# One query-term product written into the logits' PSUM bank by ScalarE, GpSimd's adds taken out, key-side sums reading PSUM

## The chip, the cores and the metric

The kernel runs on one core of a Trainium2 chip. The metric is the time of one execution on the device, in microseconds (us). A core has five engines that run side by side and wait for each other by semaphores: TensorE (PE in the profile; PEld are its weight loads), VectorE (DVE), ScalarE (ACT), GpSimd (POOL) and SyncE (SP), which issues DMAs. SBUF is the working memory, PSUM the eight banks of 128 partitions x 512 fp32 values into which PE writes.

## The reference

One transformer layer with adaptive layer norms: attention with composed heads, then a mixture of experts. The change touches the attention alone, in which 16 heads are mixed before and after the softmax, for 2 batches of 512 tokens. Cut to that:

```python
def _cross_head_proj(inputs, qw1, qw2, kw1, kw2, qdd, kdd):
    h_q = jnp.einsum('bnts,btin->btsi', inputs, qw1)
    out = inputs + jnp.einsum('btsi,btin->bnts', h_q, qw2)
    h_k = jnp.einsum('bnts,bsin->btsi', inputs, kw1)
    out = out + jnp.einsum('btsi,bsin->bnts', h_k, kw2)
    out = out + inputs * jnp.transpose(qdd, (0, 2, 1))[:, :, :, None]
    out = out + inputs * jnp.transpose(kdd, (0, 2, 1))[:, :, None, :]
    return out
logits = jnp.einsum('bnth,bnsh->bnts', q, k)
logits = _cross_head_proj(logits, pre_qw1, pre_qw2, pre_kw1, pre_kw2, pre_qdd, pre_kdd)
logits = jnp.where(mask, logits, jnp.finfo(jnp.float32).min)
probs = jax.nn.softmax(logits, axis=-1)
probs = _cross_head_proj(probs, post_qw1, post_qw2, post_kw1, post_kw2, post_qdd, post_kdd)
o = jnp.einsum('bnts,bnsh->bnth', probs, v)
```

The index i has two values (R = 2): h_q and h_k are two [t, s] planes each, shared by all 16 heads. For a head, the query term is `HQ[0] * w[t, 0] + HQ[1] * w[t, 1]` with a weight for each row t.

## The kernel before, in words

The program is written by hand for each engine, with explicit semaphores. After the projections, a loop over the two batches b first makes the shared planes HQ (copied from PSUM by ScalarE) and HK (copied by VectorE, line 944, from matmuls of line 1271), and then runs the head loop: 4 groups g of 4 heads m, and for each head 4 tiles of 128 query rows. A step k of a group is tile t = k % 4 of head m = k // 4. With the causal mask tile t needs 128*(t+1) key columns, so the four tiles of a head have 128, 256, 384 and 512 columns.

Each engine walks through the steps in its own order (the functions `step`), some parts lagging by several steps: transposes by 6 (T_LAG), key sums by 7 (K_LAG), values by 8 (V_LAG). Software lag and semaphores alone set the order; each engine's queue is first in, first out.

- ScalarE, step k: `product(k + 2)` writes HQ[0]*w to YT[t] (line 682) and HQ[1]*w to ZT[t] (line 683), both in SBUF; `weights(k - 1)` (line 712) waits for VectorE's reciprocal; `transposed(k - 6)` (line 720) copies the transposed probabilities from bank 4 or 5 to PT; `exponential(k)` (line 701) waits for VectorE's read of the logits; once per head `key_product` (lines 694 and 695) makes the key term of tile 0's keys.
- GpSimd, step k: `term(k)` adds ZT to YT (line 498); `key_sum` adds the two key products (line 505) into KZ; `diagonals` (line 483) and `sum_diagonal` (line 529) make diagonal matrices with weights.
- PE, step k: `logits(k)` accumulates in bank k % 4 the product of queries and keys (line 1303), the key term through KZ (line 1308) and through diagonals (line 1312), and the mask (line 1313); `transposes(k - 6)` (line 1323) writes the normalized transposed probabilities to bank 4 or 5; `values(k - 8)` (line 1338) multiplies PT with V in 32 columns. An fp32 matmul shows as two instructions in the trace.
- VectorE, step k: the reciprocal of the row sums (line 969); `logits(k)` reads the bank, adds YT and takes the row minimum, in one instruction (line 960, shown as CUSTOM_DVE_ANT_0); `key_sums(k - 7)` adds PT times a weight to Hk, twice (line 989); `query_sums(k - 1)` adds the probabilities times a weight to Hp, twice (line 979); every eighth step `own_outputs` (lines 998 and 999).

Bank k % 4 is free for logits(k) when VectorE has read logits(k - 4) (`logit_read`). Banks 4 and 5 are free for transposes(k) when ScalarE has copied transposes(k - 2) (`pt_ready`); that copy itself waits for VectorE's key_sums two steps before it (`hk_added`), as they read the PT buffer that it overwrites. PE's logits of tile 0 wait for the key term (`kz_ready`).

Of the kernel before, what the change touches and what calls it, by code (L numbers as in the profile page):

```python
# [11 lines left out]
P = 128  # L12
F32 = mybir.dt.float32
BF16 = mybir.dt.bfloat16
ALU = mybir.AluOpType
# [30 lines left out]
def adaln_layer(nc, x, w_qkv, w_oT, dw1, qkw, dd_w, router_w, gate_w, up_w, down_w,  # L46
# [23 lines left out]
    with ExitStack() as ctx:  # L70
# [41 lines left out]
        def part(*shape):  # L112
# [124 lines left out]
        own_read, sums_clear, term_ready, rsum_ready, w1r_ready, rd_ready, hk_added, kz_prod, kz_ready = (  # L237
            sem(n) for n in ("own_read", "sums_clear", "term_ready", "rsum_ready", "w1r_ready", "rd_ready", "hk_added", "kz_prod", "kz_ready"))
# [173 lines left out]
        def _(pool):  # L412
# [35 lines left out]
            with pool.Fori(0, B) as b:  # L448
# [42 lines left out]
                def step(g, k, last):  # L491
                    def term(k):

                        t, m = at(k)
                        y = YT[t][:, 0:P * (t + 1)]
                        pool.wait_ge(prod_ready, (b * G + g) * STEPS + (k + 1))
                        pool.sem_inc(pool_step, 1)
                        pool.tensor_tensor(y, y, ZT[t][:, 0:P * (t + 1)], ALU.add).then_inc(term_ready, 1)

# [31 lines left out]
                    if k < STEPS or not last:  # L531
                        term(k)
# [42 lines left out]
        def _(act):  # L575
# [68 lines left out]
            with act.Fori(0, B) as b:  # L644
# [26 lines left out]

                def step(g, k, last):
                    base = (b * G + g) * STEPS

                    def product(k):

                        t, m = at(k)
                        if k % 8 == 0:
                            act.wait_ge(w2_ready, (b * G + g) * 2 + (k // 8 + 1))

                        act.wait_ge(logit_read, base + (k - 3 + C_LOGIT))
                        act.activation(YT[t][:, 0:P * (t + 1)], HQ[:, 0, TRI[t]:TRI[t + 1]], ACT.Copy, scale=Wq2[:, t, 0, m:m + 1])  # L682
                        act.activation(ZT[t][:, 0:P * (t + 1)], HQ[:, 1, TRI[t]:TRI[t + 1]], ACT.Copy,
                                       scale=Wq2[:, t, 1, m:m + 1]).then_inc(prod_ready, 1)
# [29 lines left out]
                    def transposed(k):  # L714
# [4 lines left out]
                        act.wait_ge(hk_added, base + (k - 1 + C_HP))  # L719
# [72 lines left out]
        def _(dve):  # L792
# [104 lines left out]
            with dve.Fori(0, B) as b:  # L897
# [50 lines left out]
                def step(g, k, last):  # L948
                    base = (b * G + g) * STEPS

                    def logits(k):
# [3 lines left out]
                        dve.wait_ge(term_ready, base + (k + 1))  # L955

# [3 lines left out]
                        dve.tensor_tensor_reduce(out=XH[m % 2][:, TRI[t]:TRI[t + 1]], in0=bank[k % 4][:, 0:P * (t + 1)], in1=YT[t][:, 0:P * (t + 1)],  # L960
# [21 lines left out]
                    def key_sums(k):  # L982
# [4 lines left out]
                        for r in range(R):  # L987
                            hk = Hk[:, r, TRK[s]:TRK[s + 1]]
                            ins = dve.scalar_tensor_tensor(hk, PT[:, k % 2, 0:P * (TI - s)], weight(b, s, 3, r, g * 4 + (m + k // STEPS * 4)), hk, ALU.mult, ALU.add)  # L989
# [166 lines left out]
        def _(pe):  # L1156
# [76 lines left out]
            with pe.Fori(0, B) as b:  # L1233
# [50 lines left out]
                pe.sem_inc(pe_step, 1)  # L1284
                def step(g, k, last):
                    base = (b * G + g) * STEPS

                    def logits(k):
# [8 lines left out]
                        if t < SUMMED:  # L1297
                            pe.wait_ge(kz_ready, (b * G + g) * 4 * SUMMED + (k // TI * SUMMED + (t + 1 + SUMMED)))

                        pe.wait_ge(logit_read, base + (k - 3 + C_LOGIT))  # L1300
# [4 lines left out]
                                  start=True, stop=False, tile_position=(row, 0))  # L1305

                        for s in range(min(SUMMED, t + 1)):
                            pe.matmul(bk[:, s * P:(s + 1) * P], KZ[m % 2][s][:, P * (t - s):P * (t - s + 1)], ident[:, :], start=False, stop=False)  # L1308
                        for s in range(SUMMED, t + 1):
                            for r in range(R):  # L1310
                                off = TRK[s] + P * (t - s)
                                pe.matmul(bk[:, s * P:(s + 1) * P], HK[:, r, off:off + P], DG[:, p, s, r, j, :], start=False, stop=False)  # L1312
                        pe.matmul(bk[:, t * P:(t + 1) * P], ident_b[:, :], mask_b[:, :], start=False, stop=True).then_inc(logit_mm, 1)

                    def transposes(k):
# [5 lines left out]
                        pe.wait_ge(pt_ready, base + (k - 1 + C_E))  # L1321
# [216 lines left out]
```

## Time and profile before

| | |
|---|---|
| median of 3 runs | 803.74 us (803.68 to 807.79) |
| the profiled execution: span | 799.5 us |
| head loop of batch 0, of batch 1 | 104.4 to 343.1 us, 412.7 to 650.2 us |
| PE, DVE, ACT, POOL busy over the span | 89%, 78%, 50%, 45% |

The span runs from the first to the last instruction of one execution, taken by the hardware profiler; the median is over other executions, and is measured around the program, so some microseconds lie outside the span. An engine is busy while an instruction of it runs, held up or not; matmuls are pipelined, so a busy PE isn't PE at its peak. PEclk, the granted clock, is the share of TensorE's full clock that the chip granted in a stretch. A group of instructions shows its busy time, the mean duration of one in ns, and the idle time of its engine just before them with what ended it ("<-").

### The profile page before, as it was taken

The numbers are of one execution on the slowest core, as the hardware profiler recorded it, in microseconds if no ns is written. First come the engines' busy times: TensorE is split into PE (matmuls) and PEld (weight loads), VectorE is DVE, ScalarE is ACT, GpSimd is POOL, SyncE is SP. The second block draws the span as 40 slices with busy tenths as digits, with TensorE's granted clock in tenths as the row PEclk, the third lists the DMA queues.
The fourth block names the chain that finished last, engine by engine and source line by source line (L and its number), as shares of the span: only waits on it lengthen the run. The fifth ranks groups of instructions, "written<-read, shape, count | busy, mean of one in ns | idle before, by whom it ended". The sixth has DMA issues, their size and how long they took to land.

```text
span 799.5 us, 14860 instructions
## 1 busy us (share of the span) xinstructions
PE 710.7 (89%) x3888; PEld 557.5 (70%) x3889; DVE 621.1 (78%) x1352; ACT 402.2 (50%) x1067; POOL 359.7 (45%) x499
## 2 busy tenths in 40 slices
PE   3999999998989999887899999998999888599990
PEld 1886667887868878765757778887868786555550
DVE  4456869899999999953669999999999954764333
ACT  2446577567666666320557666666665520222320
POOL 1002567566665665300358666666655500332103
PEclk9999999599896969689799888796978869689996
DMA  8000100000000000000032011010000030012313
GB/s 292 34 1 1 28 1 14 14 1 13 13 0 13 13 0 2 1 1 2 9 89 64 2 54 52 0 52 13 6 7 1 1 116 4 1 53 67 80 52 119
DMA packets 20788, 25.73 MB, mean 32 GB/s; under 512 B 3328, under 2 KB 16640, under 8 KB 20736
## 3 DMA queue, kind: packets, MB, share of 16 engines
q1 hardware_dynamic: 19200, 20.92, 8.7%
q0 software_dynamic: 1536, 4.20, 1.9%
q8 instruction: 23, 0.38, 0.2%
q14 instruction: 29, 0.24, 0.1%
HBM read 14.62 MB, written 6.29 MB: 26 GB/s over the span
## 4 chain that ended last, share of the span: by engine, by line
PE 51%; DVE 19%; issue 14%; POOL 6%; ACT 4%; DMA 2%; DVEq 2%; SPq 1%; POOLq 0%; ACTq 0%
DVE early L979 8%; PE bank L1323 6%; PE bank L1303 5%; PE bank L1312 5%; PE bank L1338 5%; DVE late L989 5%; PE bank L1463 4%; PE bank L1308 3%; PE bank L1249 2%; PE bank L1376 2%; PE bank L1381 2%; PE bank L1260 2%; PE bank L1271 2%; PE bank L1192 2%; PE bank L1479 2%
## 5 line engine op out<-in xcount | busy, mean ns | idle before, releaser
L989 DVE SCALAR_TENSOR_TENSOR late<-PT,W,late 128x512 f32<-128x512 f32 (+3 forms) x256 | 217.5, 890 | 4.3 <-ACT PT L720 4.2
L1303 PE MATMUL bank<-KCg,QCg 32*128 32x128 f32 (+3 forms) x256 | 113.8, 527 | 1.8 <-issue 1.8
L1312 PE MATMUL bank<-DG,HK 128*128 128x128 f32 x768 | 114.1, 297 | 0.0
L529 POOL TENSOR_TENSOR RD<-ident,rsum 128x128 f32<-128x128 f32 x128 | 52.5, 410 | 132.9 <-DVE rsum L969 132.9
L712 ACT ACTIVATE w1r<-W,rsum 128x2 f32 x128 | 37.7, 294 | 146.8 <-DVE rsum L969 146.5
L1312 PEld LDWEIGHTS bank<-DG,HK 128*128 128x128 f32 x768 | 106.0, 213 | 0.0
L1338 PEld LDWEIGHTS bank<-VK,PT 128*128 128x128 f32 x640 | 102.3, 235 | 0.0
L1338 PE MATMUL bank<-VK,PT 128*128 (+1 forms) x640 | 100.4, 295 | 0.0
L979 DVE SCALAR_TENSOR_TENSOR early<-late,w1r,early 128x128 f32<-128x128 f32 (+3 forms) x128 | 93.5, 769 | 1.0 <-ACT w1r L712 1.0
L979 DVE SCALAR_TENSOR_TENSOR early<-X,w1r,early 128x128 f32<-128x128 f32 (+3 forms) x128 | 84.4, 698 | 3.7 <-ACT w1r L712 3.7
L1308 PEld LDWEIGHTS bank<-ident,big 128*128 128x128 f32 x256 | 41.7, 205 | 63.9 <-issue 60.2
L1323 PE MATMUL bank<-RD,late 128*128 128x128 f32 x320 | 60.6, 328 | 15.2 <-ACT PT L720 12.4
L1308 PE MATMUL bank<-ident,big 128*128 128x128 f32 x256 | 68.0, 351 | 0.0
L483 POOL TENSOR_TENSOR DG<-ident,Wk 128x512 f32<-128x512 f32 x48 | 66.9, 1397 | 0.2
L720 ACT ACTIVATE PT<-bank 128x512 f32<-128x512 f32 (+3 forms) x128 | 54.1, 423 | 24.1 <-PE bank L1338 13.0
L1323 PE MATMUL bank<-RD,X 128*128 128x128 f32 x320 | 58.6, 321 | 8.5 <-ACT PT L720 8.5
L1323 PEld LDWEIGHTS bank<-RD,late 128*128 128x128 f32 x320 | 49.2, 225 | 20.9 <-ACT PT L720 19.7
L505 POOL TENSOR_TENSOR big<-big,kz_other 128x512 f32<-128x512 f32 x32 | 45.4, 1419 | 38.0 <-ACT kz_other L695 38.0
L459 POOL COPY late<-big 128x256 f32 x8 | 4.3, 534 | 127.6 <-ACT W L623 65.7
L1323 PEld LDWEIGHTS bank<-RD,X 128*128 128x128 f32 x320 | 48.3, 222 | 11.5 <-ACT PT L720 10.4
L682 ACT ACTIVATE Y<-HQ,Wq 128x128 f32<-128x128 f32 (+2 forms) x96 | 51.0, 531 | 0.4 <-ACT HQ L663 0.4
L1303 PEld LDWEIGHTS bank<-KCg,QCg 32*128 32x128 f32 x256 | 41.0, 199 | 9.3 <-issue 4.0
(220 smaller groups left out, 1343.0 us busy)
## 6 DMA issues: line engine op xcount, KB each, us to landing
slots_in<-late SPq DMA_DIRECT2D x1, 2048.0 KB, 12.0
QCg<-QC SPq DMA_DIRECT2D x16, 128.0 KB, 2.2
KCg<-KC SPq DMA_DIRECT2D x16, 128.0 KB, 2.3
big<-in_gate_w SPq DMA_DIRECT2D x8, 256.0 KB, 2.8
big<-in_up_w SPq DMA_DIRECT2D x8, 256.0 KB, 2.9
big<-in_down_w SPq DMA_DIRECT2D x8, 256.0 KB, 4.0
DG<-slots_in POOLq DMA_DIRECT2D x16, 128.0 KB, 2.4
slots_out<-PT SPq DMA_DIRECT2D x16, 128.0 KB, 2.4
```

Source lines behind the costliest of these rows:

```text
L483: pool.tensor_tensor(DG[:, p, s, :, :, :], bc(bc(ident[:, :], 1, 2), 1, R), bc(Wk2[:, s, :, 2 * p:2 * p + 2], 3, P), ALU.mult).then_inc(pa ...
L505: pool.tensor_tensor(z, z, KZ[2][s], ALU.add).then_inc(kz_ready, 1)
L529: pool.tensor_tensor(RD[:, m % 2 * TI + t, :], ident[:, :], rsum[:, t:t + 1].broadcast_to([P, P]), ALU.mult).then_inc(rd_ready, 1)
L682: act.activation(YT[t][:, 0:P * (t + 1)], HQ[:, 0, TRI[t]:TRI[t + 1]], ACT.Copy, scale=Wq2[:, t, 0, m:m + 1])
L720: act.activation(PT[:, k % 2, 0:P * (TI - s)], bank[4 + k % 2][:, 0:P * (TI - s)], ACT.Copy).then_inc(pt_ready, 1)
L979: ins = dve.scalar_tensor_tensor(hp, XH[m % 2][:, TRI[t]:TRI[t + 1]], w1r[:, t, r:r + 1], hp, ALU.mult, ALU.add)
L989: ins = dve.scalar_tensor_tensor(hk, PT[:, k % 2, 0:P * (TI - s)], weight(b, s, 3, r, g * 4 + (m + k // STEPS * 4)), hk, ALU.mult, ALU.add)
L1303: pe.matmul(bk[:, 0:P * (t + 1)], QCg[row:row + 32, P * t:P * (t + 1)], KCg[row:row + 32, 0:P * (t + 1)], start=True, stop=False, tile_pos ...
L1308: pe.matmul(bk[:, s * P:(s + 1) * P], KZ[m % 2][s][:, P * (t - s):P * (t - s + 1)], ident[:, :], start=False, stop=False)
L1312: pe.matmul(bk[:, s * P:(s + 1) * P], HK[:, r, off:off + P], DG[:, p, s, r, j, :], start=False, stop=False)
L1323: mm = pe.matmul(bank[4 + k % 2][:, (t - s) * P:(t - s + 1) * P], XH[m % 2][:, TRI[t] + s * P:TRI[t] + (s + 1) * P], RD[:, m % 2 * TI + t, ...
L1338: mm = pe.matmul(bank[6 + p][:, (t * 2 + j) * 2 * HD:(t * 2 + j + 1) * 2 * HD], PT[:, k % 2, (t - s) * P:(t - s + 1) * P], VK[:, s, bass.d ...
```

## The change

Of the two query-term products, ScalarE now writes the first into the logits' bank (PSUM) instead of YT, and the second to ZT as before. PE's matmuls of line 1303 then accumulate onto it (start=False). VectorE adds ZT as it reads the bank, where it added YT. GpSimd's `term` and its semaphore go. For this, PE's logits(k) waits for `prod_ready` (ScalarE's product(k), which itself waits for `logit_read` as before) instead of `logit_read`. Once per batch, PE first writes the four banks with a matmul of 512 columns each, with start=True, and ScalarE waits for these (`seedable`) ahead of its first product; PE issues them behind its waits for the copies of HQ and HK.

VectorE's key sums read the transposed probabilities in bank 4 or 5 instead of the copy PT (they still wait for `pt_ready`). So PE's transposes(k) now wait for key_sums(k - 2) (`hk_added`) instead of `pt_ready`, and ScalarE's copy to PT no longer waits for `hk_added`.

```diff
@@ -489,14 +489,6 @@
                     diagonals(0, 0, s)
 
                 def step(g, k, last):
-                    def term(k):
-
-                        t, m = at(k)
-                        y = YT[t][:, 0:P * (t + 1)]
-                        pool.wait_ge(prod_ready, (b * G + g) * STEPS + (k + 1))
-                        pool.sem_inc(pool_step, 1)
-                        pool.tensor_tensor(y, y, ZT[t][:, 0:P * (t + 1)], ALU.add).then_inc(term_ready, 1)
-
                     def key_sum(head, s):
 
                         z = KZ[head % 2][s]
@@ -528,8 +520,6 @@
                         pool.wait_ge(rsum_ready, (b * G + g) * STEPS + (k + 1))
                         pool.tensor_tensor(RD[:, m % 2 * TI + t, :], ident[:, :], rsum[:, t:t + 1].broadcast_to([P, P]), ALU.mult).then_inc(rd_ready, 1)
 
-                    if k < STEPS or not last:
-                        term(k)
                     if k == 0:
                         for s in range(SUMMED):
                             key_sum(0, s)
@@ -669,6 +659,8 @@
                         hq(t - 1)
                 act.wait_ge(hq_copied, (b + 1) * 8)
 
+                act.wait_ge(seedable, b + 1)
+
                 def step(g, k, last):
                     base = (b * G + g) * STEPS
 
@@ -679,7 +671,7 @@
                             act.wait_ge(w2_ready, (b * G + g) * 2 + (k // 8 + 1))
 
                         act.wait_ge(logit_read, base + (k - 3 + C_LOGIT))
-                        act.activation(YT[t][:, 0:P * (t + 1)], HQ[:, 0, TRI[t]:TRI[t + 1]], ACT.Copy, scale=Wq2[:, t, 0, m:m + 1])
+                        act.activation(bank[k % 4][:, 0:P * (t + 1)], HQ[:, 0, TRI[t]:TRI[t + 1]], ACT.Copy, scale=Wq2[:, t, 0, m:m + 1])
                         act.activation(ZT[t][:, 0:P * (t + 1)], HQ[:, 1, TRI[t]:TRI[t + 1]], ACT.Copy,
                                        scale=Wq2[:, t, 1, m:m + 1]).then_inc(prod_ready, 1)
 
@@ -716,7 +708,6 @@
                         act.wait_ge(pt_mm, base + (k + 1 + C_PT))
 
                         act.wait_ge(pv_mm, base + (k - 1 + C_E))
-                        act.wait_ge(hk_added, base + (k - 1 + C_HP))
                         act.activation(PT[:, k % 2, 0:P * (TI - s)], bank[4 + k % 2][:, 0:P * (TI - s)], ACT.Copy).then_inc(pt_ready, 1)
 
                     if k == 0:
@@ -952,12 +943,10 @@
 
                         t, m = at(k)
                         dve.wait_ge(logit_mm, base + (k + 1))
-                        dve.wait_ge(term_ready, base + (k + 1))
-
                         dve.wait_ge(pt_mm, base + (k - 7 + C_PT))
                         dve.wait_ge(hp_added, base + (k - 7 + C_HP))
                         dve.sem_inc(dve_step, 1)
-                        dve.tensor_tensor_reduce(out=XH[m % 2][:, TRI[t]:TRI[t + 1]], in0=bank[k % 4][:, 0:P * (t + 1)], in1=YT[t][:, 0:P * (t + 1)],
+                        dve.tensor_tensor_reduce(out=XH[m % 2][:, TRI[t]:TRI[t + 1]], in0=bank[k % 4][:, 0:P * (t + 1)], in1=ZT[t][:, 0:P * (t + 1)],
                                                  scale=1.0, scalar=3e38, op0=ALU.add, op1=ALU.min,
                                                  accum_out=rowmin[:, t:t + 1]).then_inc(logit_read, 1)
 
@@ -986,7 +975,7 @@
                         dve.wait_ge(hk_added, base + (k - 3 + C_HP))
                         for r in range(R):
                             hk = Hk[:, r, TRK[s]:TRK[s + 1]]
-                            ins = dve.scalar_tensor_tensor(hk, PT[:, k % 2, 0:P * (TI - s)], weight(b, s, 3, r, g * 4 + (m + k // STEPS * 4)), hk, ALU.mult, ALU.add)
+                            ins = dve.scalar_tensor_tensor(hk, bank[4 + k % 2][:, 0:P * (TI - s)], weight(b, s, 3, r, g * 4 + (m + k // STEPS * 4)), hk, ALU.mult, ALU.add)
                         ins.then_inc(hk_added, 1)
 
                     def own_outputs(p):
@@ -1282,6 +1271,11 @@
                 pe.wait_ge(hq_copied, (b + 1) * 8)
                 pe.wait_ge(hk_copied, (b + 1) * 8)
                 pe.sem_inc(pe_step, 1)
+
+                for i in range(4):
+                    mm = pe.matmul(bank[i][:, :].rearrange("p (a t) -> p a t", t=P), ident_b[:, :], bc(mask_b[:, :], 1, TI), start=True, stop=True)
+                mm.then_inc(seedable, 1)
+
                 def step(g, k, last):
                     base = (b * G + g) * STEPS
 
@@ -1297,20 +1291,20 @@
                         if t < SUMMED:
                             pe.wait_ge(kz_ready, (b * G + g) * 4 * SUMMED + (k // TI * SUMMED + (t + 1 + SUMMED)))
 
-                        pe.wait_ge(logit_read, base + (k - 3 + C_LOGIT))
+                        pe.wait_ge(prod_ready, base + (k + 1))
                         pe.sem_inc(pe_step, 1)
 
                         pe.matmul(bk[:, 0:P * (t + 1)], QCg[row:row + 32, P * t:P * (t + 1)],
                                   KCg[row:row + 32, 0:P * (t + 1)],
-                                  start=True, stop=False, tile_position=(row, 0))
+                                  start=False, stop=False, tile_position=(row, 0), skip_group_check=True)
 
                         for s in range(min(SUMMED, t + 1)):
-                            pe.matmul(bk[:, s * P:(s + 1) * P], KZ[m % 2][s][:, P * (t - s):P * (t - s + 1)], ident[:, :], start=False, stop=False)
+                            pe.matmul(bk[:, s * P:(s + 1) * P], KZ[m % 2][s][:, P * (t - s):P * (t - s + 1)], ident[:, :], start=False, stop=False, skip_group_check=True)
                         for s in range(SUMMED, t + 1):
                             for r in range(R):
                                 off = TRK[s] + P * (t - s)
-                                pe.matmul(bk[:, s * P:(s + 1) * P], HK[:, r, off:off + P], DG[:, p, s, r, j, :], start=False, stop=False)
-                        pe.matmul(bk[:, t * P:(t + 1) * P], ident_b[:, :], mask_b[:, :], start=False, stop=True).then_inc(logit_mm, 1)
+                                pe.matmul(bk[:, s * P:(s + 1) * P], HK[:, r, off:off + P], DG[:, p, s, r, j, :], start=False, stop=False, skip_group_check=True)
+                        pe.matmul(bk[:, t * P:(t + 1) * P], ident_b[:, :], mask_b[:, :], start=False, stop=True, skip_group_check=True).then_inc(logit_mm, 1)
 
                     def transposes(k):
 
@@ -1318,7 +1312,7 @@
 
                         pe.wait_ge(rd_ready, base + (k - s + TI + C_HP))
 
-                        pe.wait_ge(pt_ready, base + (k - 1 + C_E))
+                        pe.wait_ge(hk_added, base + (k - 1 + C_HP))
                         for t in range(s, TI):
                             mm = pe.matmul(bank[4 + k % 2][:, (t - s) * P:(t - s + 1) * P], XH[m % 2][:, TRI[t] + s * P:TRI[t] + (s + 1) * P],
                                            RD[:, m % 2 * TI + t, :], start=True, stop=True)
```

The first hunk, left out here, only renames the semaphore `term_ready` to `seedable`.

## Rows read from the trace of the kernel before

**Rows 1.** The page: busy time, share of the span and instructions of each engine.

```profile
PE 710.7 (89%) x3888; PEld 557.5 (70%) x3889; DVE 621.1 (78%) x1352; ACT 402.2 (50%) x1067; POOL 359.7 (45%) x499
```

**Rows 2.** Windows, the two head loops: length, busy us (instructions) by engine, clock, DMA share, GB/s.

```profile
104.40:343.10 238.70, 226.18 (x1344) 185.91 (x1344) 223.77 (x464) 149.10 (x408) 146.06 (x197) 0.85 0.03 7
412.70:650.20 237.50, 224.65 (x1344) 184.81 (x1344) 226.34 (x464) 148.79 (x408) 146.08 (x197) 0.85 0.10 28
```

**Rows 3.** Timeline of PE (start, length, operation): first logits matmuls of some heads, loop 0.

```profile
104.44 0.45 PE L1303 MATMUL bank<-KCg,QCg 32*128 32x128 f32 x2 [0.90 <-issue]
...
121.08 0.48 PE L1303 MATMUL bank<-KCg,QCg 32*128 32x128 f32 x2
...
211.66 0.48 PE L1303 MATMUL bank<-KCg,QCg 32*128 32x128 f32 x2
...
223.52 0.48 PE L1303 MATMUL bank<-KCg,QCg 32*128 32x128 f32 x2
...
312.57 0.48 PE L1303 MATMUL bank<-KCg,QCg 32*128 32x128 f32 x2
```

**Rows 4.** Groups: the page's row for line 989; the others by form, 120 to 340 us.

```profile
L989 DVE SCALAR_TENSOR_TENSOR late<-PT,W,late 128x512 f32<-128x512 f32 (+3 forms) x256 | 217.5, 890 | 4.3 <-ACT PT L720 4.2
...
L989 DVE SCALAR_TENSOR_TENSOR late<-PT,W,late 128x512 f32<-128x512 f32 x32 | 36.2, 1170 | 0.3 <-ACT PT L720 0.3
...
L498 POOL TENSOR_TENSOR Y<-Y,hT 128x512 f32<-128x512 f32 x15 | 20.7, 1381 | 0.0
...
L960 DVE CUSTOM_DVE_ANT_0 late<-bank,Y 128x512 f32<-128x512 f32 x8 | 5.5, 686 | 4.4 <-PE bank L1313 4.3
```

**Rows 5.** Groups by form, 331 to 349 us; then line 1116 (duration min/median/max in ns).

```profile
L989 DVE SCALAR_TENSOR_TENSOR late<-PT,W,late 128x512 f32<-128x512 f32 x2 | 1.4, 750 | 0.3 <-ACT PT L720 0.3
...
L1116 DVE SCALAR_TENSOR_TENSOR X<-bank,Y x24: 424/424/426, 705.8 to 777.0; 128x256 f32<-128x256 f32 x24
```

**Rows 6.** Timeline, all engines, ahead of loop 0.

```profile
95.74 0.40 ACT L682 ACTIVATE Y<-HQ,Wq 128x128 f32<-128x128 f32 x1 [0.20 <-ACT HQ L663]
...
96.74 0.49 ACT L683 ACTIVATE late<-HQ,Wq 128x256 f32<-128x256 f32 x1
...
100.18 0.70 ACT L695 ACTIVATE kz_other<-HK,Wk 128x512 f32<-128x512 f32 x1
...
101.06 1.27 POOL L505 TENSOR_TENSOR big<-big,kz_other 128x512 f32<-128x512 f32 x1 [3.92 <-ACT kz_other L695]
...
103.58 0.29 DVE L944 COPY HK<-bank 128x128 f32<-128x128 f32 x1 [0.15 <-PE bank L1271]
```

**Rows 7.** Timeline of PE, and of DVE where it waited for PE.

```profile
210.70 0.89 PE L1323 MATMUL bank<-RD,X 128*128 128x128 f32 x6
...
212.45 0.66 PE L1323 MATMUL bank<-RD,X 128*128 128x128 f32 x4
...
255.56 0.89 PE L1323 MATMUL bank<-RD,late 128*128 128x128 f32 x6
...
255.95 0.69 DVE L960 CUSTOM_DVE_ANT_0 X<-bank,Y 128x512 f32<-128x512 f32 x1 [0.49 <-PE bank L1313]
```

**Rows 8.** Timeline, all engines: the last logits of loop 0 and the end of the drain.

```profile
320.98 1.12 PE L1303 MATMUL bank<-KCg,QCg 32*128 32x512 f32 x2
...
327.91 0.67 DVE L960 CUSTOM_DVE_ANT_0 late<-bank,Y 128x512 f32<-128x512 f32 x1
...
328.51 1.75 DVE L989 SCALAR_TENSOR_TENSOR late<-PT,W,late 128x512 f32<-128x512 f32 x2
...
343.12 1.54 PE L1364 MATMUL bank<-ident,early 128*128 128x128 f32 x6 [0.82 <-DVE O L999]
```

**Rows 9.** Windows of 5 us in the loops.

```profile
220.00:225.00 5.00, 4.71 (x32) 3.55 (x32) 4.91 (x16) 2.60 (x9) 3.25 (x8) 1.00 0.00 0
...
500.00:505.00 5.00, 4.07 (x30) 3.29 (x28) 4.96 (x15) 3.69 (x12) 2.53 (x6) 0.98 0.00 0
505.00:510.00 5.00, 5.00 (x18) 3.79 (x19) 5.00 (x9) 3.05 (x10) 3.12 (x4) 0.50 0.00 0
```

More of the change, by code:

```diff
@@ L236, in adaln_layer @@
         w2_ready, pair_ready, vw_ready = sem("w2_ready"), sem("pair_ready"), sem("vw_ready")
-        own_read, sums_clear, term_ready, rsum_ready, w1r_ready, rd_ready, hk_added, kz_prod, kz_ready = (
-            sem(n) for n in ("own_read", "sums_clear", "term_ready", "rsum_ready", "w1r_ready", "rd_ready", "hk_added", "kz_prod", "kz_ready"))
+        own_read, sums_clear, seedable, rsum_ready, w1r_ready, rd_ready, hk_added, kz_prod, kz_ready = (
+            sem(n) for n in ("own_read", "sums_clear", "seedable", "rsum_ready", "w1r_ready", "rd_ready", "hk_added", "kz_prod", "kz_ready"))
         logit_mm, logit_read, prod_ready = sem("logit_mm"), sem("logit_read"), sem("prod_ready")
```

## The prediction

> **What bounds the kernel now.** I read the page first: PE is busy 89% of the span and DVE 78%, so the averages point at PE [rows 1]. The windows over the two head loops (one per batch, 16 heads each) say otherwise. Each loop lasts about 238 us, 60% of the span together; in it DVE is busy 94%, PE 95%, but at a mean granted clock of 0.85 [rows 2]. Of TensorE's two levels (1.2 and 2.4 GHz), 0.85 means that about 30% of the loop ran at the lower one. So who waits for whom? The starts of the first logits matmul of a head (line 1303, 128 columns) give the pace: from 121.08 to 312.57 thirteen heads pass, 14.73 us each. At the upper level and never waiting, PE takes 11.86 us for a head, from 211.66 to 223.52 [rows 3]. DVE works 223.8 us for 16 heads, 14.0 us each, without a gap worth naming [rows 2]. DVE sets the pace; PE waits for it, its clock falls behind such a wait, and PE then makes up for it at full speed until it waits again.
>
> Why is DVE so slow? The key-side sums (line 989) take 217.5 us for 32 heads, 6.8 us a head, 1.17 us for a 128x512 instruction. The read of the logits (line 960), as wide and with its first input in PSUM, takes 0.69 us while GpSimd works just as much [rows 4]. At the end of a loop, where GpSimd has nothing left, the same key-side instruction takes 0.75 us [rows 5]. An instruction with two SBUF tensors and GpSimd hold each other up; one with a PSUM tensor isn't held up.
>
> **The change part by part.**
> *Key-side sums read the bank.* Their first input moves to PSUM, the operation stays. Line 1116 is this operation with a bank as input: 0.42 us at 256 columns [rows 5]; with 0.69 us at 512 [rows 4] the four widths cost 0.69, 0.56, 0.42 and 0.29 us. Twice each is 3.9 us a head, and about 0.07 us of each of the eight lies over its neighbour (the read from 327.91 lasts 0.67, the key sums start at 328.51) [rows 8]: 3.4 us instead of 6.8. DVE falls from 14.0 to 10.6 us a head.
> *GpSimd's adds go.* Four instructions per head, of 1.38 us at 512 columns [rows 4]; the four forms hold 57 of the 220 us that the view covers, 3.9 us of GpSimd a head. Nothing of the rest gets slower by that; the query-side sums, two SBUF tensors still, are held up less. Bounds for that gain: 0 and 1.4 us a head (what the 128x512 form loses against the uncontended 0.75 us, taken over all forms). DVE then needs 9.2 to 10.6 us a head, less than PE's 11.86. PE becomes the bound.
> *ScalarE writes one product into the bank.* The number of ScalarE's instructions stays. A write to PSUM isn't in the trace; the nearest rows are its writes to SBUF, 0.40 us at 128 columns and 0.49 at 256 [rows 6]. I take them unchanged. ScalarE is busy 149 us per loop, 9.3 us a head [rows 2], so some tenths either way stay off the path.
> *PE's waits.* Matmuls stay the same in number and shape but for four 512-column seeds per loop. logits(k) now waits for ScalarE's product(k), and transposes(k) for key_sums(k-2) on DVE instead of an earlier copy. PE used to run up to three steps ahead of DVE there; now its transposes in step j need DVE's key sums of step j-1, and everything of PE behind them (values, the next logits) is queued behind that wait. It costs at one place per head: after the four-block logits. DVE starts to read 0.39 us after PE has begun its next transposes [rows 7], needs 0.60 for the read and 0.62+0.69 for two 512-column key sums, and some 0.1 to signal and to load weights again: 2.4 us. Up to the waiting transposes PE has 1.75 us of work (210.70 to 212.45) [rows 7]. So PE idles about 0.65 us per head. At the other three steps DVE's share (1.3 to 2.5 us) is shorter than PE's (2.9 us and more). A head costs 11.86+0.65 = 12.5 us.
>
> Against this stands a rule of the Trainium skill (VectorE: DVE Perf Modes, the section on the TRN2 errata): a PSUM source costs VectorE 120 fixed cycles, an SBUF source 58, some 0.065 us more per instruction. By it, an estimate, the two key sums on that path would add 0.13 us a head to the stall, 4 us in all. The rows show the other sign: 0.42 us with the bank [rows 5] lies on the line of the reads, and 0.69 is under 0.75; the sum goes by the rows.
>
> *The start of a loop.* Before, ScalarE made products 0 and 1 and the key product of head 0 while PE still worked on HK. Now all of ScalarE's queue stands behind `seedable`, which PE gives after HK's last copy (103.58+0.29 = 103.87) and four seeds, say 105.6. Then run in a row: products 0 and 1, 1.49 us (95.74 to 97.23); the key product, two of 0.70 with overlap, 1.33 us; GpSimd's sum, 1.45 us from ScalarE's end (100.88) to 102.33 [rows 6]. PE starts at about 109.9 and not at 104.44 [rows 3]: +5.4 us per loop (4 if the seeds cost nothing and the queues overlap, 6.5 if each hand-over takes 0.3 us more). PE is idle over 4 us there, against 0.93 us in the slice behind which its clock fell below [rows 9]. I count one low stretch at the start: half of some 8 us, +4 us (0 to 7).
>
> *The sum.* Head 0's and 1's logits take 16.64 us, PE already at work all the time [rows 3]; then 13 heads at 12.5 are 162.5. Together 179.1 against 208.13 now (104.44 to 312.57): -29. DVE now reads the last logits 6.9 us after their first matmul (320.98 to 327.91) [rows 8]; as a follower it does so after 2.7+0.4 us: -3.8. The drain behind (327.91 to 343.12) [rows 8] is a chain of transposes, copies and sums over both engines; its key sums get cheaper, its waits longer: 0, plus or minus 2. With the start, 9.4, a loop is 23 us shorter; the second loop, 1.2 us shorter now [rows 2], 22. Without further falls of the clock: 803.7-45 = 758. The profiled execution has a span of 799.5 us, 4.2 below the median; the difference is taken to stay.
>
> **TensorE's clock.** It fell behind idle time: in 500 to 505 us PE was busy 4.07 of 5 us and the next 5 us ran at 0.50; in 220 to 225 it was busy 4.71 and stayed at 1.00 [rows 9]. The new stall of 0.65 us a head lies between the two, and near the values' 32-column matmuls, where PE does little. In the windows of 5 us there are nine low stretches of 7 to 20 us inside the two loops, their ends left out; they cost little now, since DVE is behind anyway. With PE as the bound, one of 10 to 14 us costs half its length less the stall, 5.5 us, in full. I expect one or two in each loop, 8 us per loop: 758+17 = 775.
>
> **The rivals.**
> (A) *The clock falls as often as now*, four or five times a loop. For it: the stall comes with every head. Against: it is shorter than the idle time ahead of the falls. 758+2x4.5x5.5 = 807 at worst; with shorter low stretches and stalls that vanish in them 785 to 800. The Trainium skill (TensorE: Matmul & The Clock Gate, on psum-queue depth-cycling) speaks for this one: frequent short idles between groups of matmuls make the clock swing. Chance 0.25.
> (B) *It doesn't fall at all* but at the start: 750 to 762. Chance 0.2.
> (C) *DVE stays the bound*, because key sums with a bank are no cheaper behind `late`, their other SBUF tensor: what is left is GpSimd's lighter load, 0 to 1.4 us a head in 26 heads, against the start's 19 us in both loops: 787 to 823. Against it stands line 960's flat 0.69 us. Chance 0.05.
> (D) *Slower, by lockstep.* Product(k) stands behind exponential(k-3) in ScalarE's queue, which waits for DVE's read, which waits for PE: a ring through three engines. Its tight place is product(3) behind the exponential of tile 0 and the 1.33 us key product: about 3.3 us after DVE's read, while PE's steps of tiles 1 and 2, half of its 11.86 us, lie between. Slack about 2 us. Slower begins where a head costs 13x(h-14.7)+5.6 = 0, h = 14.3, 2.4 us of idle per head more than PE's own work; as that also holds the clock low, I price it at 815 to 840. Chance 0.06.
> (E) *The change does less than it says*: the stall hits two places a head (own_outputs, every second head, and query sums still held up by GpSimd put DVE late at tile 2 as well): 0.5 us more a head, 16 us in all, 775 to 795. Chance 0.1.
>
> **How the numbers follow.** Forecast 775 us (its own range 762 to 788), chance 0.34; B 0.2, A 0.25, E 0.1, C 0.05, D 0.06. From 750 to 798 all but the worst of A and B, C and D is in. About 0.5% (4 us) is what can be told from no change. Faster by more: forecast, B, E and most of A, 0.88. Within: a bit of A and C, 0.06. Slower: D and part of C, 0.06.
>
> **What would show it.** Line 989's 128x512 at 0.69 to 0.75 us; DVE in the loops at 80% or less, most of its idle time put down to PE's mask matmul (line 1313); heads of 12.5 us at the upper level, with PE idle only ahead of line 1323, released by DVE's line 989, once a head; the first line 1303 of a loop 5 us later after HK's last copy. Wrong: idle time ahead of line 1303 put down to ScalarE's line 683 (D), key sums above 0.9 us (C), or more than two low stretches in a loop's middle (A).

## The result, and the profile after

The change makes the kernel slower: 844.98 us (median of 4 runs, 840.29 to 846.32) against 804.14 us (median of 4 runs, 803.68 to 807.79) for the kernel before on the same chip, a ratio of 1.049 with a 95% interval of 1.044 to 1.055. The forecast was 775 us. Some runs are over 1.5% longer than the fastest of their kernel; the ratios leave these out, the medians don't. The profiled execution took 846.32 us, its span 844.7 us. Lines move: the logits matmul is line 1297 now (1303 before), the transposes are 1317 (1323), the mask matmul 1307 (1313), the read of the logits 949 (960), the key-side sums 978 (989), the query-side sums 968 (979), ScalarE's two products 674 and 675 (682 and 683). The kernels of the experiments differ from these by a few lines more.

The page of the changed kernel: busy time by engine, the chain that ended last by engine, and three groups.

```profile
PE 747.6 (89%) x3896; PEld 581.4 (69%) x3897; DVE 503.5 (60%) x1352; ACT 406.4 (48%) x1067; POOL 211.5 (25%) x371
...
PE 74%; DVE 11%; issue 6%; DMA 2%; POOL 2%; ACT 1%; DVEq 1%; SPq 1%; POOLq 0%; ACTq 0%
...
L978 DVE SCALAR_TENSOR_TENSOR late<-bank,W,late 128x512 f32<-128x512 f32 (+3 forms) x256 | 128.5, 544 | 10.6 <-ACT PT L711 10.3
...
L1317 PE MATMUL bank<-RD,X 128*128 128x128 f32 x320 | 61.8, 335 | 12.6 <-DVE late L978 12.6
L1317 PE MATMUL bank<-RD,late 128*128 128x128 f32 x320 | 61.3, 332 | 12.0 <-DVE late L978 11.7
```

Against [rows 1] DVE fell from 621.1 to 503.5 us and POOL from 359.7 to 211.5: the relief that the change aims at is there. Against [rows 4] the key-side sums fell from 217.5 to 128.5 us. But PE is busy 37 us longer with the same matmuls (and eight seeds): the granted clock, mean over the span, fell from 0.87 to 0.84. Its transposes wait 24 us for those key-side sums. The sum of these waits is nothing new; on the page before, the same transposes waited as long, for ScalarE's copy:

```profile
L1323 PE MATMUL bank<-RD,late 128*128 128x128 f32 x320 | 60.6, 328 | 15.2 <-ACT PT L720 12.4
...
L1323 PE MATMUL bank<-RD,X 128*128 128x128 f32 x320 | 58.6, 321 | 8.5 <-ACT PT L720 8.5
```

New are the releaser and the way the waits are spread, as shown below. The groups of the changed kernel by form, 120 to 340 us:

```profile
L978 DVE SCALAR_TENSOR_TENSOR late<-bank,W,late 128x512 f32<-128x512 f32 x28 | 19.7, 744 | 0.0
L978 DVE SCALAR_TENSOR_TENSOR late<-bank,W,late 128x384 f32<-128x384 f32 x28 | 15.9, 611 | 0.0
L978 DVE SCALAR_TENSOR_TENSOR late<-bank,W,late 128x256 f32<-128x256 f32 x28 | 12.2, 478 | 0.1
...
L968 DVE SCALAR_TENSOR_TENSOR early<-X,w1r,early 128x512 f32<-128x512 f32 x16 | 11.3, 745 | 0.5 <-ACT w1r L704 0.5
...
L978 DVE SCALAR_TENSOR_TENSOR late<-bank,W,late 128x128 f32<-128x128 f32 x26 | 7.9, 344 | 0.0
...
L949 DVE CUSTOM_DVE_ANT_0 X<-bank,hT 128x512 f32<-128x512 f32 x8 | 5.5, 692 | 14.8 <-PE bank L1307 14.8
...
L675 ACT ACTIVATE hT<-HQ,Wq 128x512 f32<-128x512 f32 x15 | 10.6, 709 | 0.0
L674 ACT ACTIVATE bank<-HQ,Wq 128x512 f32<-128x512 f32 x15 | 10.1, 675 | 0.0
```

DVE now waits for PE (14.8 us ahead of one form of the read); its 512-column sums take 0.74 to 0.75 us whether they read the bank or SBUF, against 1.17 [rows 4]. The windows of the two loops, from the first logits of head 0 to those of head 15 (columns as in [rows 2]):

```profile
109.79:331.99 222.20, 213.66 (x1194) 171.98 (x1194) 145.03 (x410) 140.07 (x378) 69.17 (x126) 0.81 0.03 8
441.52:667.00 225.48, 216.49 (x1195) 174.30 (x1195) 145.11 (x410) 139.91 (x378) 69.14 (x126) 0.80 0.09 24
```

DVE is busy 65% there, PE 96%, at a granted clock of 0.81 and 0.80. Before, the same way took 208.13 us in loop 0 [rows 3]. The start of loop 0, and one head at the upper level, in the timeline (PE first, then DVE):

```profile
104.11 1.02 PE L1276 MATMUL bank<-mask_b,ident_b 128*128 128x512 bf16 x4 [0.43 <-issue]
109.79 0.64 PE L1297 MATMUL bank<-KCg,QCg 32*128 32x128 f32 x2 [4.66 <-POOL big L497]
...
211.03 0.48 PE L1297 MATMUL bank<-KCg,QCg 32*128 32x128 f32 x2
...
212.62 0.68 PE L1317 MATMUL bank<-RD,late 128*128 128x128 f32 x4 [0.64 <-DVE late L978]
...
223.71 0.48 PE L1297 MATMUL bank<-KCg,QCg 32*128 32x128 f32 x2
...
210.46 0.69 DVE L949 CUSTOM_DVE_ANT_0 X<-bank,hT 128x512 f32<-128x512 f32 x1 [1.58 <-PE bank L1307]
...
211.07 1.41 DVE L978 SCALAR_TENSOR_TENSOR late<-bank,W,late 128x512 f32<-128x512 f32 x2
```

A head takes 223.71-211.03 = 12.68 us where PE alone needs 11.86. DVE reads the logits (210.46 to 211.15), makes two key sums (211.07 to 212.48), and only then do PE's transposes start (212.62), after a stand of 0.64 us. That is the wait that the change moved from ScalarE's copy to VectorE's sums. Windows of 5 us (PE busy, its instructions, granted clock, DMA share, GB/s):

```profile
110.00:115.00 5.00, 5.00 (x16) 0.50 0.00 0
...
225.00:230.00 5.00, 4.69 (x32) 1.00 0.23 52
230.00:235.00 5.00, 5.00 (x37) 1.00 0.00 0
235.00:240.00 5.00, 4.36 (x33) 0.96 0.00 0
240.00:245.00 5.00, 5.00 (x19) 0.50 0.00 0
```

Behind such stands the clock falls to its lower level, again and again. Over the whole span the trace has 24 stretches at it, 276 us together (15 and 208 us before). Between the first logits of head 2 and those of head 15, both loops together, PE stands 24 times, 22 times for about 0.64 us and twice longer (0.78 and 1.32 us). Right behind 13 of the 24 a low stretch begins, behind the other 11 none, and no low stretch there begins anywhere else. Of the 26 head-to-head intervals from head 2 on, 13 take 17.4 to 20.7 us instead of 12.7. In the kernel before PE stood 19 times there (stands over 0.15 us), 17 us in sum against 16 now.

### The profile page after: what moved, and what is told of

The parts are those of the page before. It is cut to its first block, busy times and chain, and to the rows that moved or that the text cites. A ratio compares the mean times of both kernels' runs of the same rounds, so it can differ in the third digit from the quotient of the medians.

```text
span 844.7 us, 14612 instructions
## 1 busy us (share of the span) xinstructions
PE 747.6 (89%) x3896; PEld 581.4 (69%) x3897; DVE 503.5 (60%) x1352; ACT 406.4 (48%) x1067; POOL 211.5 (25%) x371
## 4 chain that ended last, share of the span: by engine, by line
PE 74%; DVE 11%; issue 6%; DMA 2%; POOL 2%; ACT 1%; DVEq 1%; SPq 1%; POOLq 0%; ACTq 0%
PE bank L1306 13%; PE bank L1297 12%; PE bank L1317 10%; PE bank L1332 8%; PE bank L1302 6%; DVE late L978 5%; PE bank L1457 4%; PE bank L1370 2%; PE bank L1375 2%; PE bank L1260 2%; PE bank L1181 2%; PE bank L1249 2%; PE bank L1473 2%; PE bank L1238 2%; PE bank L1190 2%
## 5 line engine op out<-in xcount | busy, mean ns | idle before, releaser
L978 DVE SCALAR_TENSOR_TENSOR late<-bank,W,late 128x512 f32<-128x512 f32 (+3 forms) x256 | 128.5, 544 | 10.6 <-ACT PT L711 10.3
L1297 PE MATMUL bank<-KCg,QCg 32*128 32x128 f32 (+3 forms) x256 | 124.1, 570 | 10.3 <-POOL big L497 9.3
L1306 PE MATMUL bank<-DG,HK 128*128 128x128 f32 x768 | 128.0, 322 | 0.0
L1306 PEld LDWEIGHTS bank<-DG,HK 128*128 128x128 f32 x768 | 120.0, 237 | 0.0
L968 DVE SCALAR_TENSOR_TENSOR early<-late,w1r,early 128x128 f32<-128x128 f32 (+3 forms) x128 | 75.7, 632 | 3.9 <-ACT w1r L704 3.9
L674 ACT ACTIVATE bank<-HQ,Wq 128x128 f32<-128x128 f32 (+3 forms) x128 | 66.3, 518 | 19.4 <-PE bank L1276 19.4
L1302 PE MATMUL bank<-ident,big 128*128 128x128 f32 x256 | 74.4, 379 | 0.0
L968 DVE SCALAR_TENSOR_TENSOR early<-X,w1r,early 128x128 f32<-128x128 f32 (+3 forms) x128 | 65.3, 551 | 1.9 <-ACT w1r L704 1.9
L1317 PEld LDWEIGHTS bank<-RD,late 128*128 128x128 f32 x320 | 50.6, 231 | 17.2 <-issue 11.7
L483 POOL TENSOR_TENSOR DG<-ident,Wk 128x512 f32<-128x512 f32 x48 | 54.8, 1145 | 0.2
L693 ACT ACTIVATE X<-X,rowmin 128x128 f32<-128x128 f32 (+1 forms) x64 | 35.4, 554 | 18.5 <-DVE rowmin L949 18.5
```

The lines of the kernel that those rows point to most:

```text
L483: pool.tensor_tensor(DG[:, p, s, :, :, :], bc(bc(ident[:, :], 1, 2), 1, R), bc(Wk2[:, s, :, 2 * p:2 * p + 2], 3, P), ALU.mult).then_inc(pa ...
L674: act.activation(bank[k % 4][:, 0:P * (t + 1)], HQ[:, 0, TRI[t]:TRI[t + 1]], ACT.Copy, scale=Wq2[:, t, 0, m:m + 1])
L968: ins = dve.scalar_tensor_tensor(hp, XH[m % 2][:, TRI[t]:TRI[t + 1]], w1r[:, t, r:r + 1], hp, ALU.mult, ALU.add)
L978: ins = dve.scalar_tensor_tensor(hk, bank[4 + k % 2][:, 0:P * (TI - s)], weight(b, s, 3, r, g * 4 + (m + k // STEPS * 4)), hk, ALU.mult, A ...
L1297: pe.matmul(bk[:, 0:P * (t + 1)], QCg[row:row + 32, P * t:P * (t + 1)], KCg[row:row + 32, 0:P * (t + 1)], start=False, stop=False, tile_po ...
L1317: mm = pe.matmul(bank[4 + k % 2][:, (t - s) * P:(t - s + 1) * P], XH[m % 2][:, TRI[t] + s * P:TRI[t] + (s + 1) * P], RD[:, m % 2 * TI + t, ...
```

## The experiments

Theory 1: TensorE's transposes now wait for VectorE's key-side sums; that stands TensorE still once a head, and the stand drops its clock. Theory 2: the chain of product, logits and read in one bank is at fault. "After" is the changed kernel. The expectations call the stall 0.82 us, which is the whole excess of a head (12.68-11.86), of which PE stands for 0.64.

### e1: key sums from PT again, products still in the bank

```diff
-hk, bank[4 + k % 2][:, 0:P * (TI - s)], weight(...)
+hk, PT[:, k % 2, 0:P * (TI - s)], weight(...)
-pe.wait_ge(hk_added, base + (k - 1 + C_HP))
+pe.wait_ge(pt_ready, base + (k - 1 + C_E))
```

(with the copy's old wait on `hk_added`.)

> The changed kernel with one part undone: the key sums read PT in SBUF again and TensorE's transposes wait for ScalarE's copy instead of VectorE's key sums. The product in the logits' bank, GpSimd's missing adds and the seeds at a loop's start stay. Theory 1 (the stall of 0.82 us a head ahead of tile 0's transposes, which is there because TensorE now waits for VectorE's key sums, is what lets the granted clock fall again and again): the stall goes, low stretches fall from 24 to about 15, 775 to 795 us. Theory 2 (TensorE loses its time to the chain of ScalarE's product, TensorE's logits and VectorE's read in one bank): the heads and the falls stay as in the changed kernel, 835 to 845 us. The start of a loop is 5.3 us late in both.

Measured 753.22 us, ratio to before 0.926 (0.913 to 0.940). Windows of this kernel, then its groups by form (120 to 340 us):

```profile
140.00:300.00 160.00, 160.00 (x1138) 133.68 (x1137) 147.11 (x393) 125.12 (x346) 68.26 (x115) 1.00 0.04 9
```

```profile
L979 DVE SCALAR_TENSOR_TENSOR late<-PT,W,late 128x512 f32<-128x512 f32 x32 | 24.2, 798 | 0.3 <-ACT PT L712 0.3
...
L969 DVE SCALAR_TENSOR_TENSOR early<-late,w1r,early 128x512 f32<-128x512 f32 x16 | 11.6, 763 | 0.0
```

PE is busy 160.00 of 160 us at 1.00, and every head from head 2 of loop 0 and from head 3 of loop 1 takes 11.86 us. The loops still start badly, as in after: low stretches of 14 and 48 us lie over their first heads. The kernel is faster than I had allowed, since of the falls that the kernel before has inside the loops none is left. This half of the change is worth 56 us (809.25, the kernel before beside it, less 753.22); the other half gives back about 92 us (844.98-753.22, from two series whose kernel before lay at 804 and 809 us). Theory 2 is out.

### e2 and e11: the key-sum part alone

The kernel before with the opposite edit: bank as input, `pe.wait_ge(hk_added, ...)`, no seeds, GpSimd's adds in place, and ScalarE's copy without its wait on `hk_added`. e11 is the same kernel run again.

> The kernel before with only the key-sum part of the change: VectorE's key sums read the bank, TensorE's transposes wait for them. The logits' products and GpSimd's adds stay as before, and there are no seeds. Theory 1 (the wait on the key sums makes the stall and the stall the falls): stall and falls as in the changed kernel, without the late start, 815 to 835 us. Theory 2 (the product in the bank does the harm): no slower than before, 760 to 805 us.

> e2_key_sums_alone once more, in more rounds, since its four runs lay apart (one at 799, three at 825 us), so that no ratio came of them. By the theory most runs lie at 815 to 830 us, above the kernel before; if the 799 is the usual time, the key-sum part alone costs nothing and the theory would owe an answer.

Medians 824.71 us against 809.25, and 823.6 against 804.77. The runs lie wide apart (799 to 837 us; those of before 798 to 821), and the lowest among them, 799.2, 808.3 and 813.2 us, lie within those of before. So no ratio is given, and that this half alone makes the kernel slower is not shown. Heads at the upper level take 12.62 us, as the theory has it. The trace of e11 (120 to 340 us) shows something else, as GpSimd's adds are in place here:

```profile
L988 DVE SCALAR_TENSOR_TENSOR late<-bank,W,late 128x512 f32<-128x512 f32 x30 | 21.1, 744 | 0.0
```

With the bank as input the key sum keeps its 744 ns beside these adds, where it took 1170 ns with PT [rows 4].

### e5: the wait alone

e1 with one line added ahead of the transposes:

```diff
 pe.wait_ge(pt_ready, base + (k - 1 + C_E))
+pe.wait_ge(hk_added, base + (k - 1 + C_HP))
```

> The kernel of e1_key_sums_from_pt (key sums read PT, 753 us) with one wait added: TensorE's transposes wait for VectorE's key sums too, as they do in the changed kernel, though nothing reads the bank for long. Theory (the wait, and not VectorE's read of the bank, makes the stand at tile 0 and with it the falls of the clock): a head goes back from 11.86 to 12.7 to 13.2 us at the upper level, low stretches from 8 to over 20, 835 to 865 us. Rival (the bank read itself holds TensorE up): 750 to 765 us.

842.43 us against 807.65, ratio 1.048 (1.028 to 1.068). Its timeline, and its windows:

```profile
211.19 0.68 PE L1319 MATMUL bank<-RD,late 128*128 128x128 f32 x4 [0.64 <-DVE late L979]
```

```profile
140.00:300.00 160.00, 153.07 (x902) 125.04 (x902) 115.22 (x309) 100.98 (x276) 53.72 (x94) 0.84 0.04 9
```

The same stand of 0.64 us, the falls are back (clock 0.84, 18 low stretches; over 20 were expected), and one wait costs 89 us (842.43-753.22), while VectorE reads SBUF as before. So it is the wait, not the read of the bank.

### e3 and e8: the stand filled with work

After, with bf16 matmuls into columns of the bank that nobody reads, four in e3 and two in e8:

```diff
+if t == 0:
+    for _ in range(4):
+        pe.matmul(bk[:, P:4 * P]..., ident_b[:, :], bc(ones_b[:, :], 1, 3), start=False, stop=False, ...)
 pe.matmul(bk[:, t * P:(t + 1) * P], ident_b[:, :], mask_b[:, :], ...).then_inc(logit_mm, 1)
```

> The changed kernel with four matmuls of 384 columns more in each head, ahead of the mask matmul of tile 0's logits, into columns of that bank that nobody reads (work added that changes no output). They take about 0.64 us of TensorE where it would otherwise stand for 0.82 us. Theory 1 (the stand lets the clock fall): a head stays at about 12.7 us at the upper level and low stretches become few, 765 to 785 us though TensorE does more. Theory 2 (the clock falls because TensorE does much work, or for a reason that has nothing to do with the stand): 845 to 860 us.

> The kernel of e3_fill with two filler matmuls a head instead of four: they take about 0.32 us of TensorE, so that it stands for about 0.5 us of a head of 12.7 us instead of 0.2 us (e3_fill) or 0.82 us (the changed kernel). If the clock answers by degrees: some low stretches, between 8 and 24, 790 to 830 us. If only a full fill helps: as the changed kernel, 840 to 850 us. If a small fill is enough: as e3_fill, 780 to 788 us.

e3: 784.68 us, 0.971 (0.962 to 0.980). e8: 790.11 us, 0.982 (0.971 to 0.994). e8's timeline and windows:

```profile
189.62 0.57 PE L1320 MATMUL bank<-RD,X 128*128 128x128 f32 x3 [0.31 <-DVE late L978]
```

```profile
140.00:260.00 120.00, 117.00 (x810) 95.05 (x810) 97.49 (x271) 91.61 (x248) 44.29 (x82) 1.00 0.04 9
```

The heads keep their 12.7 us, so PE gets on no sooner than in after; only the clock stays at 1.00. More work, 60 us less time (844.98-784.68). The traces give the falls' price apart from the wait's own: the 26 intervals from head 2 on take 399.4 us in after and 331.7 in e3, and at e1's 11.86 us they would be 308.4. So 67.7 us are the falls and 23 the longer heads and the filler. At the loops' start e3 is worse than after, by 5.6 and 7.1 us over heads 0 and 1, which is why the whole kernel gains only 60. The smaller fill leaves a stand of 0.31 us, and from head 3 on no low stretch follows it up to the last head's first logits, in either loop. e8 ends 2 us above the 780 to 788 us expected for that case; its trace has a low stretch of 48 us at the start of loop 1, where e3 has one of 27. What a stand between 0.31 and 0.64 us would do is not shown.

### e4: VectorE does the awaited sums first

After, with `key_sums(k - K_LAG)` moved to the head of VectorE's step, ahead of `sum_inverted` and `logits`.

> The changed kernel with one move: VectorE's step starts with the key sums that TensorE's transposes wait for, ahead of the reciprocal and the read of the logits. Theory 1: the stall of 0.82 us goes, a head takes 11.9 us at the upper level as before, few low stretches: 745 to 765 us. Theory 2 (the clock falls for another reason than that stall): heads may be 11.9 us at the upper level, but half of them still see a low stretch, 820 to 845 us. A third way: the later read of the logits makes a new stall of TensorE or ScalarE, 790 to 830 us.

758.68 us, 0.943 (0.932 to 0.954). From head 2 on heads take 11.86 us, some 12.0 to 12.5. PE's waits between 125 and 280 us (us in total, times, longest) are down to one:

```profile
PE bank L1317 <- DVE late L978: 0.5, 1, 0.5
```

No low stretch lies between 131 and 305 us. So the bank as input can be kept, if the order on VectorE follows the new wait.

### e10: GpSimd's adds as idle work

e1, with GpSimd's 128 adds of the old sizes put back at the old places, into `YT`, which nobody reads (work added, no result changed):

```diff
+pool.wait_ge(prod_ready, (b * G + g) * STEPS + (k + 1))
+pool.tensor_tensor(y, HQ[:, 0, ...], HQ[:, 1, ...], ALU.add).then_inc(term_done, 1)
```

> The kernel of e1_key_sums_from_pt (753 us) with GpSimd's 128 adds put back as work that nobody reads or waits for (two SBUF tiles into a third, of the old sizes, at the old places in GpSimd's order). Theory (e1 is fast because VectorE is no longer held up by GpSimd's adds: its 512-column key sums take 798 instead of 1170 ns): the durations go back towards 1100 ns, VectorE is the bound again, 785 to 810 us. Rival (e1 is fast because the add is out of the logits' chain of waits): durations may rise, but the time stays at 750 to 765 us.

825.8 us, 1.028 (1.022 to 1.034), over the range expected. Groups by form and windows:

```profile
L990 DVE SCALAR_TENSOR_TENSOR late<-PT,W,late 128x512 f32<-128x512 f32 x28 | 32.7, 1205 | 0.0
...
L980 DVE SCALAR_TENSOR_TENSOR early<-late,w1r,early 128x512 f32<-128x512 f32 x14 | 16.9, 1248 | 0.0
```

```profile
140.00:300.00 160.00, 150.35 (x908) 123.96 (x909) 156.26 (x314) 102.41 (x283) 102.01 (x139) 0.86 0.04 9
```

Nobody waits for these adds, and yet VectorE's 512-column key sums go back from 798 to 1205 ns, and it is busy 156.26 of 160 us. They cost 73 us (825.8-753.22), the low stretches that come back with VectorE's pace included (20 of them, 8 in e1). The 26 intervals from head 2 on take 380.5 us, as long as before the change (381.8): the gain of e1 in the loops is VectorE's freedom from GpSimd. What puts e10 over its range and over the kernel before is the loops' start, where heads 0 and 1 of the two loops take 55.6 us together instead of 33.3 and begin later. The GPSIMD Engine Reference of the Trainium skill (Specifications) says that GpSimd's SBUF interfaces are shared with VectorE and contend with its instructions of two SBUF inputs; here the trace agrees, 798 against 1205 ns.

### e7, e6, e9: the start of a loop

ScalarE's products for `KZ` no longer stand behind the seeds:

```diff
-act.wait_ge(seedable, b + 1)
 ...
 if k == 0:
-    product(0)
-    product(1)
     act.wait_ge(hk_copied, b * 8 + R * SUMMED)
     for s in range(SUMMED):
         key_product(0, s)
+    act.wait_ge(seedable, b + 1)
+    product(0)
+    product(1)
```

e7 is after with it, e6 is e1 with it, e9 is e4 with it.

> The changed kernel with only that move at the start of a loop. Theory (the stand in every head is a cause of its own): the loops' falls stay, and only the start's 4 to 12 us a loop come back: 820 to 838 us. Rival (the low clock at the start sets off the falls that follow): low stretches become few, 770 to 800 us.

> The kernel of e1_key_sums_from_pt with ScalarE's order at the start of a loop changed: the two products for KZ come ahead of its wait for the seeds, not behind products 0 and 1. Theory (TensorE's first logits are 5.3 us late because GpSimd's key sum waits for ScalarE's products behind the seeds, and the stand at low clock makes heads 0 and 1 slower by 6.1 and 0.5 us): first logits near 105 instead of 108.6 to 109.8 us, heads 0 and 1 nearer to 7.5 and 9.2 us, 725 to 745 us. Rival (the seeds and the first products bound the start): 748 to 755 us. It should be the best version so far.

> The kernel of e4_key_sums_first (key sums read the bank, first in VectorE's step, 759 us) with ScalarE's products for KZ ahead of the seeds' wait, as in e6_pt_and_start. If the start's gain there (26 us) goes with any kernel whose loops don't stand: 730 to 738 us, some us behind e6_pt_and_start's 726.8. If it comes only where VectorE reads PT: 750 to 758 us.

e7 841.97 us, 1.050 (1.034 to 1.065); e6 726.77 us, 0.904 (0.891 to 0.916); e9 748.7 us, 0.932 (0.927 to 0.937). In all three the first logits come at 104.5 to 105.4 us, as meant (109.8, 108.6 and 107.9 us without it), but the gain is 3, 26 and 10 us: e7 and e9 miss what was expected. Heads 0 and 1 of loop 0 take 17.2 us in e6 and 27.7 in e7 and e9. The windows from 105 to 125 us, of e6 and then of e9:

```profile
105.00:125.00 20.00, 19.13 (x120) 1.00 0.02 5
```

```profile
105.00:125.00 20.00, 20.00 (x73) 0.56 0.00 1
```

Both did the same work up to there, with the same stand of 0.43 and 0.95 us around the seeds; the clock fell in one and held in the other, and why is open. In e9 the low stretch lies at 107 to 131 us, just where e4 had it: the earlier start only put more work of heads 0 and 1 into it. e7 also shows that the falls inside the loops are not a sequel of the late start.

### e12 and e13: the stand at the start filled too

Six more matmuls of the seeds' kind into bank 6, two ahead of the wait on `hk_copied` and four behind the seeds, in e9's kernel (e12) and e6's (e13).

> The kernel of e9_first_and_start (748.7 us) with six more 512-column matmuls of seeds' kind at the start of a loop, into bank 6 that holds nothing there: two ahead of TensorE's wait for HK's last copy and four behind the seeds, where it stands for 0.57+0.43 and 0.95 us. In e9_first_and_start heads 0 and 1 run at the lower level and take 27.7 us, in e6_pt_and_start at the upper one and 17.2 us, behind the same stand. Theory (the stand tips the clock, and a little luck of alignment decides): filled, both loops start at the upper level, 728 to 736 us. Rival (something else in that kernel's first heads holds the clock down): 745 to 752 us.

> The kernel of e6_pt_and_start (726.8 us) with the same six matmuls. Its loop 0 starts at the upper level already, its loop 1 has a low stretch in head 0 (12.26 instead of 7.48 us). By the theory that one goes too: 719 to 725 us. By the rival: 725 to 730 us.

e12 734.04 us, 0.913 (0.902 to 0.924); e13 719.1 us, 0.894 (0.887 to 0.901), the fastest version. e12 from 105 to 125 us:

```profile
105.00:125.00 20.00, 19.41 (x120) 1.00 0.00 1
```

1.00 where e9 had 0.56; heads 0 and 1 take 17.2 us in both loops. Part of it comes back as a shorter low stretch in head 2 (14.4 and 16.0 us). In e13 a low stretch of 3 us is left at the start of loop 1, where e6 has one of 10 us. Work that does nothing made the kernel 15 and 8 us faster.

## Why the prediction was wrong

Step by step, as it was put:

- *DVE falls, PE becomes the bound*: right. DVE needs 9.7 us a head (145 us for the 15 of the window), predicted 9.2 to 10.6.
- *Key sums at 0.69, 0.56, 0.42, 0.29 us*: low. They measured 0.74, 0.61, 0.48 and 0.34, 4.0 us a head (128.5/32) instead of 3.4. The row of the read (0.69) belongs to another operation; the nearer one was the uncontended 0.75 of [rows 5]. It did little harm: GpSimd's relief of the query sums was at its upper bound (745 ns). By the TRN2 errata of the Trainium skill (VectorE: DVE Perf Modes) the bank would cost some 0.065 us more, an estimate from its cycle counts. The measurement shows no such step here: 744 ns with the bank, 745 ns with two SBUF tensors in the same loop.
- *ScalarE's product unchanged*: right to 5%, 675 ns into the bank against 709 ns for the one into SBUF.
- *PE idles 0.65 us a head, a head costs 12.5*: 0.64 us in the timeline, 12.68 us a head. Right in place, cause and nearly in size; the other 0.18 us of a head stays unplaced. Likewise *first logits +5.4 us*: 109.79 against 104.44, +5.35.
- *"I expect one or two in each loop, 8 us per loop"*: here it failed. The price of a fall was right: the 26 intervals from head 2 on took 197.2+202.2 us, at 12.68 they would be 329.7; 69.7 us over 13 struck heads is 5.4 us each, I had 5.5. The number was not: 13 instead of about 3. I had set the stand of 0.65 us between two slices of [rows 9], though its size lies nearer to the idle time of the one behind which the clock fell, and had counted against rival A that it is shorter than the idle time ahead of the falls. In after all but one of the 13 falls lie behind stands of about 0.64 us. The stand comes back in every head, and e5 and e3 show that it alone makes or mends the falls. More than two low stretches in a loop's middle was my own sign of rival A; there were six and seven.

The sum, on the profiled execution: the forecast for its span was 799.5-45+17 = 771.5, it was 844.7, 73 us more. Of that 53 are the falls (69.7-17), 5 the pace (26x0.18), 7 heads 0 and 1 (25.1 and 23.3 us against 20.6 counted), and 9 the ways from the last head's logits to the next loop and to the end (109.5 us against 101.8, 177.7 against 176.0), whose cause is open.

Rival A was the mechanism: a clock that falls again and again. The Trainium skill (TensorE: Matmul & The Clock Gate, on psum-queue depth-cycling) says that frequent short idles between groups of matmuls make it swing. The trace agrees, 13 of 26 heads. But A had a chance of 0.25 only, and was priced with the kernel's falls "as often as now", nine in the loops, which ended at 807 us; "slower" had 0.06. The rival that was to be slower, D, put its stand elsewhere (ahead of the logits, by ScalarE) and did not occur: between 120 and 340 us PE waited 0.5 us in all for ScalarE there.

## What to carry to other kernels

Here, once VectorE was relieved and TensorE bound the loop, TensorE's stands counted twice, as time and through its clock. The sum of its waits didn't tell: it was the same before. Where a change makes TensorE wait for another engine's result in every iteration, look at that engine's order: moving one call on VectorE (e4), or keeping the old wait (e1), turned +5% into -6 or -7%. Filler matmuls are a cheap test: where a kernel gets faster with more work and the granted clock rises with it, as in e3, the clock was the loss.

## What was unexpected of the hardware

- With a stand of 0.64 us in a head of 12.68 us, TensorE busy 96% of the loops, the granted clock fell so often that its mean was 0.80. With 0.31 us (e8) it stayed at 1.00 from head 3 on.
- Before the change the loops' mean clock was 0.85 with VectorE as the bound, after it 0.80 with TensorE as the bound. How little the falls cost before was argued and not measured.
- Behind the same stand at the start of loop 0 the clock fell in e9 and not in e6; heads 0 and 1 took 27.7 and 17.2 us. Why is open.
- GpSimd adds that nobody waits for cost 73 us through VectorE. A key sum with a PSUM input kept 744 ns beside such adds (e11), one with two SBUF tensors took 1205 ns (e10).
